# Two-layer gated attention block: which engine issues the transfers of the negated maxima's rows

## The chip, the cores and the metric

The kernel runs on one core of a Trainium2 chip. The time is the device time of one execution in microseconds, and less is better. The core has five engines that run side by side: TensorE (PE in the profile, its weight loads PEld), VectorE (DVE), ScalarE (ACT), GpSimd (POOL) and SyncE (SP). They meet only through semaphores. A transfer (DMA) is issued by an instruction in the queue of one engine; the issue takes that engine's queue some time (rows with SPq or ACTq), and the data land later.

## The reference

For each of 32 batch elements (256 rows of 256 values, and a context of 120 rows of 512) the reference computes four gated residual steps:

```python
x = x + tanh(g_xattn[0]) * attention(layernorm(x), ctx, w_qkv, w_proj, b_proj)
x = x + tanh(g_ffn[0])   * ternary_linear(layernorm(x), weight, bias)
x = x + tanh(g_xattn[1]) * depool(layernorm(x), ctx, lens, W_in, b_in, g_res, g_init)
x = x + tanh(g_ffn[1])   * int8_linear(layernorm(x), rhs)

# attention: 16 heads of 16 values; keys and values are the context's 120 rows, then the 256 rows of x
attn = softmax(einsum('bhnd,bhmd->bhnm', q * scale, k))
out  = einsum('bhnm,bhmd->bhnd', attn, v)
```

The change lies in the attention of the first step.

## The kernel before

The program has two parts. The first, up to about 890 us, is the attention, one batch element after the other. The second, from about 920 us, takes the elements through the other three steps; the change does not touch it.

**The scores are computed twice.** The first time they stand with the queries down the partitions (L686, into the two banks `ms_ps`), and VectorE takes the negated maximum of each row (L926, into `neg`). The second time they are transposed, with the keys down the partitions (L676, into the three banks `st_ps`), so that ScalarE can take the exponentials (L1016, `exp(u)`, into `probs`) and TensorE can multiply them by the values at once (L701). In the transposed scores the maximum has to be subtracted along the free axis. That is done inside the matmul. `q6` and `k6` hold 96 partitions of queries and keys, both split into three bfloat16 parts and stacked in six slots of 16 partitions, and in partitions 96 to 98 three more rows: in `k6` ones, in `q6` the negated maxima, also split into three parts.

**How the three rows are made.** The heads are in two groups of eight, m = 0 and m = 1. When VectorE has all the maxima of a group, GpSimd splits them into `negp` (L529 to L535, `split_neg`). TensorE transposes them into the bank `aux` (L742, the jobs "neg0" and "neg1"). ScalarE copies them to `negT` (L1023, `neg_rows`). Then a transfer of 12 KB carries the 24 rows of `negT` (3 parts x 8 heads) to partitions 96 to 98 of `q6`. Before the change SyncE issues it (L443 for m = 1, L460 for m = 0), when ScalarE's copy is over. The first transposed scores of a group wait for it (L672: `d_neg`).

**The order within an iteration.** Each engine runs the same loop over b, an iteration for each batch element, with 24 steps u (HS = 24). All engines' orders are written out by hand: the table `JOBS` says at which u TensorE makes what, `AT` at which u ScalarE and VectorE come to each piece. At each u TensorE computes one transposed score block (two heads of 256 queries against 128 keys: two matmuls, here called score u), then one or two blocks of the first scores, then its job, if it has one. Score u goes to the bank u % 3, so it waits until `exp(u - 3)` has read it (L673). Scores 0 to 11 belong to the group m = 0, 12 to 23 to m = 1. In iteration b TensorE transposes neg1 of element b at u = 7, and neg0 of element b + 1 at u = 20. ScalarE makes the copy of neg1 ahead of `exp(7)`, and that of neg0 ahead of `exp(19)`. So the rows of m = 0 are wanted four scores later, at score 0 of the next iteration; those of m = 1 at score 12.

**SyncE's queue.** It is one queue in program order. In an iteration it issues: the m = 1 rows (L443), the load of x five elements ahead, the store of an input of the second part, the load of `plug`, twelve transfers that stack the parts of q and k of element b + 2, group 0 (L429 and L431 in `stack`, with a load of the context between them), the m = 0 rows (L460), a store of `powers`, and twelve stack transfers of group 1. Each waits for its own semaphore in that order.

ScalarE issues only six transfers of its own in the kernel before, all at the start: one load of x (L996) and five stack transfers (L1005).

Of the kernel before, what the change touches and what calls it, by code (L numbers as in the profile page):

```python
# [15 lines left out]
def flamingo_two_layers(  # L16
# [34 lines left out]
    KR = SLOTS * D  # L51
    KM = KR + 3
# [32 lines left out]
    with ExitStack() as ctx:  # L85
        def sb(name, shape, dt=F32):
            return ctx.enter_context(nc.sbuf_tensor(name, shape, dt))
# [4 lines left out]
        def sem(name):  # L92
            return ctx.enter_context(nc.semaphore(name))
# [31 lines left out]
        q6 = sb("q6", [P, 4, HU, S], BF16)  # L125
# [6 lines left out]
        neg = sb("neg", [P, 2, T, HU])  # L132
        negp = sb("negp", [P, 2, T, 3, HU], BF16)
        negT = sb("negT", [3 * HU, 2, S], BF16)
# [105 lines left out]
        d_neg = [sem(f"d_neg{i}") for i in range(4)]  # L240
# [65 lines left out]
        def wait(e, semaphore, value):  # L306

            if not isinstance(value, int) or value > 0:
                e.wait_ge(semaphore, value)

        def own_wait(e, semaphore, value):

            e.wait_ge(semaphore, value)
            if not isinstance(value, int):
                e.sem_inc(s_waits)

        def splits(B, m):

            return (B * 2 + m - 1) * 4

        def live(b):
            return not isinstance(b, int) or 0 <= b < NB
# [18 lines left out]
        def job_no(b, name):  # L341

            bank, at = JOBS[name][:2]
            mine = [(u, off) for m, u, _, off in JOBS.values() if m == bank]
            if isinstance(b, int):
                n = sum(live(i + off) for i in range(FIRST, b) for _, off in mine)
                return n + sum(live(b + off) for u, off in mine if u < at)
            return (b - LOOP0) * len(mine) + job_no(LOOP0, name)
# [5 lines left out]
        def wait_taken(e, b, name):  # L354

            e.wait_ge(s_free[JOBS[name][0]], job_no(b, name) + 1)
# [4 lines left out]
        def own_wait_taken(e, b, name):  # L361
            own_wait(e, s_free[JOBS[name][0]], job_no(b, name) + 1)
# [28 lines left out]
        def sync_attention(sp):  # L391

            sp.dma_start(st_qkv, w_qkv.rearrange("(o p) c -> p o c", p=P)).then_inc(d_qkv, 16)
            for dst, src in ((gates[:, 0:2], g_xattn.partition_broadcast(P)), (gates[:, 2:4], g_ffn.partition_broadcast(P))):
                sp.dma_start(dst, src).then_inc(d_gate, 16)
            sp.dma_start(lens_i[:, :], patch_lens).then_inc(d_lens, 16)
            sp.dma_start(cx[0:NP, 0, :], ctx_2048[0]).then_inc(d_cx[0], 16)
            sp.dma_start(xs[:, 1, :, :], x_rows[1]).then_inc(d_x[1], 16)
            for dst, src in (
                (bias_p[:, :], b_proj.partition_broadcast(P)),  # L400
                (bias_0[:, :], b_ternary.partition_broadcast(P)),
                (ginit[:, :], g_init[0:C].partition_broadcast(P)),
            ):
                sp.dma_start(dst, src).then_inc(d_bias, 16)
            sp.dma_start(st_proj, w_proj.rearrange("(o p) c -> p o c", p=P)).then_inc(d_proj, 16)
            for dst, src in (
                (u_in[NP:NP + 1, 0, :], b_in.rearrange("(o c) -> o c", o=1)),
                (u_in[NP:NP + 1, 1, :], b_in.rearrange("(o c) -> o c", o=1)),
            ):
                sp.dma_start(dst, src).then_inc(d_w, 16)  # L410
            for k in range(KT):
                sp.dma_start(gres_c[:, k:k + 1], g_res[k * P:(k + 1) * P].rearrange("(p o) -> p o", o=1)).then_inc(d_w, 16)
            sp.dma_start(cx[0:NP, 1, :], ctx_2048[1]).then_inc(d_cx[1], 16)

            def stack(B, par, m, between=None):

                r = 2 * par + m
                U = B * 2 + m
                wait(sp, s_st, (U - 3) * (HS // 2))
                for part, steps in ((0, 1), (1, 3), (2, 4)):  # L420
                    first = isinstance(B, int) and B * 2 + m == 0
                    if first:
                        sp.wait_ge(s_split0, steps)
                    else:
                        sp.wait_ge(s_split, splits(B, m) + steps)
                    for slot in range(SLOTS):
                        rows = slice(slot * D, slot * D + D)
                        if Q_PART[slot] == part:
                            sp.dma_start(q6[rows, r, :, :], parts[:, m, part, 0:S]).then_inc(d_stack[r], 16)  # L429
                        if K_PART[slot] == part and not (first and part < 2):  # L430
                            sp.dma_start(k6[rows, r, :, 0:KEYS], parts[:, m, part, S:FC]).then_inc(d_stack[r], 16)  # L431
                    if part == 0 and between:
                        between()

            def body(i, par):
                b, opp = i * 2 + par, 1 - par
                if isinstance(b, int) and b == NB - 1:
                    sp.wait_ge(s_st, (NB - 1) * HS)
                    for dst, src in ((st_in, w_in), (st_w1, w_int8), (st_w0, w_ternary)):
                        sp.dma_start(dst, src.rearrange("(o p) c -> p o c", p=P)).then_inc(d_row, 16)  # L440
                if live(b):
                    own_wait_taken(sp, b, "neg1")
                    sp.dma_start(q6[KR:KM, 2 * par + 1, :, :], negT[:, 1, :]).then_inc(d_neg[2 * par + 1], 16)  # L443
                if live(b + 5):
                    sp.wait_ge(s_stat0, (b + 4) * 4)
                    sp.dma_start(xs[:, b + 5, :, :], x_rows[b + 5]).then_inc(d_x[opp], 16)
                if live(b + 1):
                    own_wait(sp, s_u, (b + 1) * 4 + 4)
                    sp.dma_start(input_dram[b + 1], u_in[0:NP, opp, :]).then_inc(d_dep[opp], 16)
                if isinstance(b, int) and b == 0:  # L450
                    sp.wait_ge(s_plugs, 3)
                    sp.dma_start(plug_dram, plugs).then_inc(d_plugs, 16)
                    sp.wait_ge(d_plugs, 16)
                if live(b):
                    if live(b - 2):
                        sp.wait_ge(s_plug, b - 1)
                    sp.dma_start(plug[0:NP, par, :], plug_dram[b].partition_broadcast(NP)).then_inc(d_plug[par], 16)
                def rows_0():
                    own_wait_taken(sp, b, "neg0")
                    sp.dma_start(q6[KR:KM, 2 * opp, :, :], negT[:, 0, :]).then_inc(d_neg[2 * opp], 16)  # L460

                def load_cx():
                    own_wait(sp, s_vcx, b + 2)
                    sp.wait_ge(s_u, (b + 1) * 4 + 3)
                    sp.dma_start(cx[0:NP, opp, :], ctx_2048[b + 3]).then_inc(d_cx[opp], 16)

                if isinstance(b, int) and b == -1:
                    sp.wait_ge(s_counts, 2)
                    sp.dma_start(count_dram.rearrange("b (h l) -> h b l", l=HEX), counts_sb[:, :, :]).then_inc(d_counts, 16)
                    load_cx()  # L470
                    sp.wait_ge(d_counts, 16)
                    sp.dma_start(steps[:, 0, :], count_dram).then_inc(d_counts, 16)
                    rows_0()
                if live(b + 2):
                    stack(b + 2, par, 0, load_cx if live(b + 3) and live(b) else None)
                if live(b + 1) and live(b):
                    rows_0()
                if live(b - 1):
                    own_wait(sp, s_decay, b)
                    sp.dma_start(powers_dram[b - 1], gath[0:NP, opp, :]).then_inc(d_pow[opp], 16)  # L480
                if live(b + 2):
                    stack(b + 2, par, 1)

            iterations(sp, body)

        def pool_attention(pool):
# [508 lines left out]
        def scalar_attention(act):  # L995
# [14 lines left out]
            def body(i, par):  # L1010
                b, opp = i * 2 + par, 1 - par
# [6 lines left out]
                def neg_rows(B, iB, pB, m):  # L1018

                    wait_full(act, b, f"neg{m}")  # L1020
                    if live(B - 1):
                        act.wait_ge(d_neg[2 * (1 - pB) + m], (iB + (pB - 1) // 2) * 16 + 16)
                    act.copy(negT[:, m, :], aux[:, :].bitcast(BF16)[0:3 * HU, 0:S]).then_inc(s_free[1], 1)  # L1023

                def copy_o(B, g):
                    act.wait_ge(s_pv, (B * NG + g + 1) * NKT)
# [431 lines left out]
```

## Time and profile before

| | |
|---|---|
| time, median of 3 runs | 1109.1 us (1106.7 to 1109.81) |
| the profiled execution's own time | 1110.44 us |
| its span (first to last instruction) | 1108.6 us |
| TensorE busy | 1033.3 us, 93% |
| VectorE busy | 875.8 us, 79% |
| ScalarE busy | 798.8 us, 72% |
| GpSimd busy | 697.1 us, 63% |
| transfers q<-negT | 64, 12 KB each |

The busy times count an engine's own instructions, not waits and not the issuing of transfers. An engine that is busy for less than the span can still set the end, if others wait for it at the places where it is late. So the rows below are mostly of single places: who waits there, for whom, and how long.

### The profile page before, as it was taken

The page shows a single profiled execution, that of the slowest core. Times are in us where ns is not written, and L with a number is a line of the kernel's source. Part 1 is how long each engine was busy: PE and PEld are TensorE (multiplying, and loading weights), DVE is VectorE, ACT ScalarE, POOL GpSimd, SP SyncE. Part 2 cuts the span into 40 slices and gives each one's busy share as a digit, 9 for nine tenths or more (in the row PEclk, how much of TensorE's full clock was granted, in tenths as well). Part 3 has the DMA queues.
Part 4 walks back from the last instruction along what each step waited for, and adds up shares of the span by engine and source line. Part 5 has one row for each costly group of instructions (what it writes and reads, how often), then busy time and mean ns, then how long its engine had stood idle before and what let it go on. Part 6 is the DMA issues. An engine that isn't in the chain of part 4 may idle for free. (4 is left out here: it accounts for less than half of the span.)

```text
span 1108.6 us, 26277 instructions
## 1 busy us (share of the span) xinstructions
PE 1033.3 (93%) x8522; PEld 709.7 (64%) x8522; DVE 875.8 (79%) x2218; ACT 798.8 (72%) x1731; POOL 697.1 (63%) x1348
## 2 busy tenths in 40 slices
PE   4889999999999999999999999999999977999994
PEld 3456666666666666666666666666666545788873
DVE  6657778877877778877877888778877765899996
ACT  3367777777777777777777777777777746999983
POOL 6556666666666666666666666666666214677776
PEclk8689999999999999999999999999999996999997
DMA  7654444444444444444444444444443210223332
GB/s 149 94 111 106 113 107 108 107 107 104 105 104 105 104 107 116 107 105 104 109 105 107 109 111 116 106 107 109 98 97 91 77 32 20 73 93 110 95 107 81
DMA packets 159339, 111.30 MB, mean 100 GB/s; under 512 B 17698, under 2 KB 155364, under 8 KB 159204
## 3 DMA queue, kind: packets, MB, share of 16 engines
q1 hardware_dynamic: 158212, 108.89, 41.0%
q8 instruction: 69, 1.13, 0.5%
q10 hardware_dynamic: 992, 0.74, 0.4%
q14 instruction: 66, 0.54, 0.2%
HBM read 30.33 MB, written 16.32 MB: 42 GB/s over the span
## 5 line engine op out<-in xcount | busy, mean ns | idle before, releaser
L926 DVE TENSOR_REDUCE neg<-ms_ps 128x1 f32<-128x376 f32 x1024 | 527.2, 544 | 176.2 <-PE ms_ps L686 170.1
L1016 ACT ACTIVATE probs<-st_ps 128x512 f32<-128x512 f32 x768 | 443.2, 600 | 29.6 <-PE st_ps L676 26.2
L686 PE MATMUL ms_ps<-k,q 96*128 96x376 bf16 x1024 | 335.6, 329 | 10.5 <-DMA q<-parts 5.8
L676 PE MATMUL st_ps<-q,k 99*128 99x256 bf16 x1536 | 295.3, 274 | 14.2 <-DMA q<-negT 14.1
L676 PEld LDWEIGHTS st_ps<-q,k 99*128 99x128 bf16 x1536 | 132.8, 98 | 143.3 <-issue 41.9
L701 PE MATMUL pv_ps<-probs,v 128*32 128x256 f32 (+1 forms) x3072 | 194.5, 383 | 0.0
L724 PE MATMUL misc<-xnT,wqkvT 128*128 128x256 f32 x512 | 156.1, 388 | 1.8 <-DVE wqkvT L808 1.1
L686 PEld LDWEIGHTS ms_ps<-k,q 96*128 96x128 bf16 x1024 | 99.1, 97 | 70.4 <-DVE neg L926 43.4
L701 PEld LDWEIGHTS pv_ps<-probs,v 128*32 128x32 f32 (+1 forms) x3072 | 96.1, 110 | 55.9 <-issue 13.9
L546 POOL TENSOR_SCALAR parts<-qk 128x632 bf16<-128x632 f32 x63 | 45.2, 718 | 126.2 <-ACT qk L1084 126.2
L724 PEld LDWEIGHTS misc<-xnT,wqkvT 128*128 128x128 f32 x512 | 92.9, 196 | 6.8 <-ACT qk L1064 1.8
L1023 ACT COPY negT<-aux 24x256 bf16<-24x256 bf16 x64 | 22.9, 358 | 97.6 <-PE aux L742 97.6
L552 POOL TENSOR_TENSOR parts<-qk,parts 128x632 bf16<-128x632 f32 x63 | 88.1, 1399 | 5.3
L548 POOL TENSOR_TENSOR qk<-qk,parts 128x632 f32<-128x632 f32 x63 | 87.3, 1386 | 5.3
L529 POOL TENSOR_SCALAR negp<-neg 128x16 bf16<-128x16 f32 x64 | 13.1, 204 | 118.7 <-DVE neg L926 118.7
L732 PE MATMUL misc<-wprojT,attnT 128*128 128x256 f32 x256 | 77.5, 386 | 0.8 <-ACT attnT L1067 0.8
L727 PE MATMUL misc<-wqkvT,xnT 128*128 128x256 f32 x256 | 77.6, 384 | 0.0
L1238 PE MATMUL st_ps<-winT,probs 128*128 128x256 f32 x256 | 69.8, 395 | 8.2 <-ACT probs L1372 8.1
L1238 PEld LDWEIGHTS st_ps<-winT,probs 128*128 128x128 f32 x256 | 46.3, 191 | 19.2 <-ACT probs L1372 13.9
L1029 ACT COPY oT<-pv_ps 128x256 f32<-128x256 f32 x128 | 46.8, 366 | 9.7 <-PE pv_ps L701 9.5
L1084 ACT COPY qk<-misc 128x512 f32<-128x512 f32 x32 | 18.7, 585 | 43.0 <-PE misc L724 43.0
L748 PE MATMUL aux<-ident,oT 128*128 128x128 f32 x256 | 48.8, 272 | 0.6 <-ACT oT L1029 0.6
(201 smaller groups left out, 1754.9 us busy)
## 6 DMA issues: line engine op xcount, KB each, us to landing
k<-parts SPq DMA_DIRECT2D x379, 94.0 KB, 3.2
q<-parts SPq DMA_DIRECT2D x384, 64.0 KB, 3.0
out_dram<-xn SPq DMA_DIRECT2D x32, 256.0 KB, 2.2
xs<-in_x SPq DMA_DIRECT2D x31, 256.0 KB, 2.9
cx<-in_ctx SPq DMA_DIRECT2D x32, 240.0 KB, 3.8
recurrence_input<-u_in SPq DMA_DIRECT2D x32, 120.0 KB, 2.8
plug<-plugs SPq DMA_DIRECT2D x32, 120.0 KB, 3.4
powers<-gath SPq DMA_DIRECT2D x32, 120.0 KB, 2.0
```

Of the source, the lines that this page charges most:

```text
L548: pool.tensor_tensor(f, f, parts[:, m, 0, :], ALU.subtract).then_inc(s_split, 1)
L552: pool.tensor_tensor(parts[:, m, 2, :], f, parts[:, m, 1, :], ALU.subtract).then_inc(s_split, 1)
L676: mm = pe.matmul(st_ps[u % SR][:, j * S:(j + 1) * S], k6[0:KM, r, h, k * P:(k + 1) * P], q6[0:KM, r, h, :], start=True, stop=True)
L686: pe.matmul(ms_ps[t][:, 0:KEYS], q6[0:KR, r, h % HU, t * P:(t + 1) * P], k6[0:KR, r, h % HU, 0:KEYS], start=True, stop=True).then_inc(s_ms, 1)
L701: mm = pe.matmul(pv_ps[VW * j:VW * (j + 1), 0:S], v[0:rows, pB, k, HG * g + j, :], probs[0:rows, (2 * w + j // 2) % PR, j % 2 * S:(j % 2 + ...
L724: mm = pe.matmul(misc[:, x0 * S:(x0 + 1) * S], wqkvT[:, x1, at:at + P], xnT[:, par, x1, :], start=(x1 == 0), stop=(x1 == KT - 1), skip_gro ...
L727: mm = pe.matmul(misc[:, x0 * C:(x0 + 1) * C], xnT[:, opp, x1, x0 * P:(x0 + 1) * P], wqkvT[:, x1, 2 * C:3 * C], start=(x1 == 0), stop=(x1 ...
L732: mm = pe.matmul(misc[:, x0 * C:(x0 + 1) * C], attnT[:, x1, x0 * P:(x0 + 1) * P], wprojT[:, x1, :], start=(x1 == 0), stop=(x1 == KT - 1), ...
L748: mm = pe.transpose(aux[:, t * P:(t + 1) * P], oT[:, t * P:(t + 1) * P], ident[:, :])
L926: dve.tensor_reduce(neg[:, m, t, h % HU:h % HU + 1], ms_ps[t][:, 0:KEYS], AX.X, ALU.max, negate=True).then_inc(s_red, 1)
L1016: act.activation(probs[:, u % PR, :], st_ps[u % SR][:, :], ACT.Exp).then_inc(s_exp, 1)
L1238: pe.matmul(m1_ps[q][:, t * C:(t + 1) * C], yxT[:, k, t * P:(t + 1) * P], winT[:, k, :], start=(k == 0), stop=False)
```

## The change

The transfer of the rows moves from SyncE's queue to ScalarE's. In ScalarE's program it stands directly behind the copy that fills `negT`, and waits there for that copy's own semaphore. SyncE loses both transfers and the waits ahead of them. What is copied, what is transferred and the semaphores that TensorE waits for stay as they are.

```diff
@@ sync_attention, body
-                if live(b):
-                    own_wait_taken(sp, b, "neg1")
-                    sp.dma_start(q6[KR:KM, 2 * par + 1, :, :], negT[:, 1, :]).then_inc(d_neg[2 * par + 1], 16)
@@
-                def rows_0():
-                    own_wait_taken(sp, b, "neg0")
-                    sp.dma_start(q6[KR:KM, 2 * opp, :, :], negT[:, 0, :]).then_inc(d_neg[2 * opp], 16)
-
@@
-                    rows_0()
                 if live(b + 2):
                     stack(b + 2, par, 0, load_cx if live(b + 3) and live(b) else None)
-                if live(b + 1) and live(b):
-                    rows_0()
@@ scalar_attention, neg_rows
                     act.copy(negT[:, m, :], aux[:, :].bitcast(BF16)[0:3 * HU, 0:S]).then_inc(s_free[1], 1)
+                    wait_taken(act, b, f"neg{m}")
+                    act.dma_start(q6[KR:KM, 2 * pB + m, :, :], negT[:, m, :]).then_inc(d_neg[2 * pB + m], 16)
```

ScalarE's queue around the copy of neg0 (the first `negT` row) and up to the copy of V, in one iteration of the kernel before. `s_pv` and `s_st` are the semaphores of the values' product and of the transposed scores, `s_afull` that of a filled bank `aux`.

```order
L1087 ACTIVATE gath<-gath 120x256 [waits s_plug]
L1016 ACTIVATE probs<-st_ps 128x512 [waits s_pv,s_st] x2
L1023 COPY negT<-aux 24x256 [waits d_neg2,s_afull]
L1016 ACTIVATE probs<-st_ps 128x512 [waits s_pv,s_st]
L1029 COPY oT<-pv_ps 128x256 [waits s_afull,s_pv]
L1016 ACTIVATE probs<-st_ps 128x512 [waits s_pv,s_st] x3
L1098 COPY v<-misc 128x32x16 [waits s_vcx,s_mfull]
```

The same place in the changed kernel, whose line numbers are 8 to 10 lower here (the transfer is the new L1015):

```order
L1079 ACTIVATE gath<-gath 120x256 [waits s_plug]
L1006 ACTIVATE probs<-st_ps 128x512 [waits s_pv,s_st] x2
L1013 COPY negT<-aux 24x256 [waits d_neg2,s_afull]
L1015 DMA q<-negT 3x8x256 [waits s_afree]
L1006 ACTIVATE probs<-st_ps 128x512 [waits s_pv,s_st]
L1021 COPY oT<-pv_ps 128x256 [waits s_afull,s_pv]
L1006 ACTIVATE probs<-st_ps 128x512 [waits s_pv,s_st] x3
L1090 COPY v<-misc 128x32x16 [waits s_vcx,s_mfull]
```

One row is new. It waits for `s_afree`, which the copy ahead of it raises when it has ended. Five exps and two copies of the iteration's end now stand behind it. At the copy of neg1 the same row is added between the copy and `exp(7)`.

SyncE's queue before, from the last stack transfers of group 0 to the first of group 1, and on to the next iteration's head:

```order
L431 DMA k<-parts 16x8x376 [waits s_split]
L429 DMA q<-parts 16x8x256
L460 DMA q<-negT 3x8x256 [waits s_afree]
L480 DMA powers<-gath 120x256 [waits s_decay]
L429 DMA q<-parts 16x8x256 [waits s_split,s_st]
```

The same place in the changed kernel:

```order
L431 DMA k<-parts 16x8x376 [waits s_split]
L429 DMA q<-parts 16x8x256
L470 DMA powers<-gath 120x256 [waits s_decay]
L429 DMA q<-parts 16x8x256 [waits s_split,s_st]
```

The row of neg0 stood behind the group-0 stack and is gone; the one of neg1 (L443), at the head of the iteration, is gone in the same way.

## Rows read from the trace of the kernel before

**Rows 1.** Busy time of each engine in a stretch: PE, PEld, DVE, ACT, POOL, clock, DMA share, GB/s.
```profile
60.00:880.00 820.00, 804.03 (x7021) 534.08 (x7021) 648.27 (x1542) 609.45 (x1362) 522.83 (x959) 1.00 0.45 105
```

**Rows 2.** Waits of the whole kernel: engine, line, releaser; us, times, longest us.
```profile
PEld st_ps L676 <- DMA q<-negT: 24.3, 26, 2.0
...
PE st_ps L676 <- DMA q<-negT: 14.1, 22, 1.6
```

**Rows 3.** ScalarE in order of time, first-group copies: start, us, instruction, [idle before, releaser].
```profile
76.13 0.36 ACT L1023 COPY negT<-aux 24x256 bf16<-24x256 bf16 x1 [2.87 <-PE aux L742]
...
453.81 0.36 ACT L1023 COPY negT<-aux 24x256 bf16<-24x256 bf16 x1 [3.00 <-PE aux L742]
...
480.14 0.36 ACT L1023 COPY negT<-aux 24x256 bf16<-24x256 bf16 x1 [3.00 <-PE aux L742]
...
507.08 0.36 ACT L1023 COPY negT<-aux 24x256 bf16<-24x256 bf16 x1 [3.00 <-PE aux L742]
...
854.89 0.36 ACT L1023 COPY negT<-aux 24x256 bf16<-24x256 bf16 x1 [3.01 <-PE aux L742]
```

**Rows 4.** SyncE's issues in order of time, 453 to 485 us.
```profile
454.20 0.77 SPq L460 DMA_DIRECT2D q<-negT  x1
...
480.27 0.60 SPq L429 DMA_DIRECT2D q<-parts  x1
480.92 0.77 SPq L460 DMA_DIRECT2D q<-negT  x1
```

**Rows 5.** TensorE's matmuls in order of time, 453 to 485 us.
```profile
454.72 0.39 PE L676 MATMUL st_ps<-q,k 99*128 99x256 bf16 x2
...
456.74 0.38 PE L676 MATMUL st_ps<-q,k 99*128 99x256 bf16 x2
...
480.86 0.32 PE L686 MATMUL ms_ps<-k,q 96*128 96x376 bf16 x1
481.05 0.39 PE L676 MATMUL st_ps<-q,k 99*128 99x256 bf16 x2
...
483.80 0.39 PE L676 MATMUL st_ps<-q,k 99*128 99x256 bf16 x2 [0.57 <-DMA q<-negT]
```

**Rows 6.** Issues of L460, L1005, L429: count, ns min/median/max, first and last start.
```profile
L460 SPq DMA_DIRECT2D q<-negT x32: 762/768/843, 45.1 to 879.8; - x32
...
L1005 ACTq DMA_DIRECT2D k<-parts x5: 608/622/687, 18.8 to 21.4; - x5
...
L429 SPq DMA_DIRECT2D q<-parts x384: 562/598/2229, 17.6 to 864.4; - x192
```

**Rows 7.** SyncE's own waits: line, releaser; us, times, longest us.
```profile
SPq L443 <- ACT negT L1023: 70.5, 32, 7.0
...
SPq L460 <- ACT negT L1023: 17.8, 5, 12.2
```

**Rows 8.** ScalarE in order of time around its own stack transfers, 15 to 26 us.
```profile
19.27 0.58 ACT L1080 ACTIVATE xn<-xs,rn 128x256 f32<-128x256 f32 x1
19.50 2.57 ACTq L1005 DMA_DIRECT2D k<-parts  x4
22.17 0.71 ACT L1037 COPY cxp<-cx 120x128 f32<-120x128 f32 x2 [2.31 <-DVE parts L837]
```

**Rows 9.** ScalarE in order of time, the exp behind the copy at 480.14.
```profile
480.41 0.58 ACT L1016 ACTIVATE probs<-st_ps 128x512 f32<-128x512 f32 x1
```

**Rows 10.** ScalarE in order of time around a second-group copy, 465 to 471 us.
```profile
465.75 0.36 ACT L1023 COPY negT<-aux 24x256 bf16<-24x256 bf16 x1
466.00 0.60 ACT L1016 ACTIVATE probs<-st_ps 128x512 f32<-128x512 f32 x1
...
470.44 0.58 ACT L1084 COPY qk<-misc 128x512 f32<-128x512 f32 x1 [1.19 <-PE misc L724]
```

**Rows 11.** TensorE in order of time, score 10 of the same iteration.
```profile
468.23 0.38 PE L676 MATMUL st_ps<-q,k 99*128 99x256 bf16 x2
```

**Rows 12.** SyncE in order of time, its first stack transfers.
```profile
17.62 3.41 SPq L429 DMA_DIRECT2D q<-parts  x5
```

## The prediction

> **What bounds the kernel now.** I read the stretch table first, then the waits, then single iterations on one clock. Between 60 and 880 us, where the 32 batch elements go through attention, TensorE is busy 804 of 820 us at full granted clock [rows 1]: whatever holds it there comes back one for one at the end. Of what holds it, one wait touches this change: its transposed scores (L676) wait for the rows of the negated maxima, 14.1 us in 22 waits; its weight loads, which start earlier, show 24.3 us for the same [rows 2].
>
> The rows on their way, in one iteration. ScalarE copies the transposed maxima out of PSUM at 480.14 (0.36 us, so to 480.50) [rows 3]. SyncE is then still issuing a stack transfer, and comes to this one at 480.92 [rows 4]. TensorE is at the scores that need the rows 0.57 us before they have landed, and starts at 483.80 [rows 5]. The iteration before shows the other case: copy at 453.81, issue at 454.20, 0.03 us after the copy's end [rows 3, 4], and no wait listed for the scores at 456.74 [rows 5]. From the third last scores matmul of the iteration (call it score 22) to the first of the next (score 0) it is 2.02 us there (454.72 to 456.74) and 2.75 us in the other (481.05 to 483.80) [rows 5]. Only the distance from copy to issue differs much.
>
> Copy to copy, the iteration without the wait takes 26.33 us (453.81 to 480.14), the one with it 26.94 (480.14 to 507.08) [rows 3]: a hold of 0.73 us costs 0.61, and 0.12 comes back. From 76.13 to 854.89 there are 29 iterations in 778.76 us; at 26.33 each they would take 763.57. So the late rows cost 15.2 us in all, 0.5 an iteration. That is close to the 14.1 us of the waits, and it is the whole of what earlier rows can give.
>
> **What the change removes.** SyncE loses 64 issues of 0.77 us [rows 6] and two waits an iteration. Nobody gains by that except the rows themselves: SyncE already stands idle 70.5 us for the second group's copy [rows 7], and no other transfer of the loop is late enough to stand among the waits that I build on. I value the freed SyncE at 0; below and above, one microsecond either way. The rows of the first group now leave behind the copy in every iteration. Before, an issue 0.39 us after the copy's start made score 0 start 2.93 us after it (453.81 to 456.74), without a wait. The full 15.2 us are saved, if TensorE arrives as before.
>
> **What it adds, at the first group (neg0).** It doesn't arrive as before. ScalarE's queue stood: copy, exp, copy of the output, three exps. Now the transfer stands between the copy and that first exp (exp 19), and it waits for the copy's end. The exp cannot start under it. Step by step from the copy's start:
> - copy over at 0.36, as now; the wait lets go about 0.03 later, as on SyncE;
> - the issue itself. SyncE takes 0.768 us for this transfer in the median. ScalarE has five issues in the trace, of stack transfers, 0.622 in the median, against 0.598 for stack issues of SyncE [rows 6]. In that ratio (1.04) this one is 0.80 us on ScalarE;
> - the next ScalarE instruction starts 0.10 us behind the last issue (19.50 + 2.57 = 22.07, next 22.17) [rows 8].
> So exp 19 starts at 0.36 + 0.03 + 0.80 + 0.10 = 1.29 instead of 0.27 (480.41 - 480.14) [rows 3, 9]. It is 1.02 late; I take 1.0.
>
> Who waits for exp 19? There are three score banks, so score 22 needs exp 19. It ends at 480.99 now, and score 22 starts at 481.05. The matmul ahead of it started at 480.86 [rows 5, 9]. TensorE has no slack there: the full 1.0 us lands on it. From there to score 0 all is TensorE's own work, 2.02 us, so score 0 comes at 0.91 + 1.0 + 2.02 = 3.93 after the copy. The rows, issued at 0.39, needed at most 2.93 in the undisturbed iteration. They are not waited for any more, and the next bound is the exp.
>
> How much comes back? After a wait at score 0 it was 0.12. There VectorE had run ahead on maxima that TensorE had already given it. A wait two microseconds earlier holds VectorE's next inputs as well, so I count nothing back and keep 0.12 as the other end.
>
> **At the second group (neg1).** The same 1.0 us falls behind the copy at 465.75. Score 10 needs the exp behind it, which now starts 0.25 after the copy and would end near 467.6; score 10 starts at 468.23 [rows 10, 11]. After two more exps ScalarE stands idle 1.19 us until 470.44, so the delay is gone by then. The rows are wanted at score 12, past 470. This edit costs 0, hidden by TensorE's matmuls; the cover is 0.6 us, and each 0.1 us beyond it would cost 3 us over the kernel.
>
> **The sum.** 31 of the 32 first-group copies have an exp behind them (the first, at the fill, has none for several microseconds). 31 x 1.0 = +31.0; late rows gone, -15.2; SyncE and the second group 0. That is +15.8 us. The profiled execution took 1110.44 us (span 1108.6 and 1.8 around it), 1.3 above the median of 1109.1; on the median it gives 1125.
>
> Bounds of the unknown, ScalarE's hold. Low: issue 0.77 as on SyncE, next start 0.05 behind (the gap between two issues of SyncE, 480.87 to 480.92 [rows 4]), 0.12 back: 0.36 + 0.03 + 0.77 + 0.05 - 0.27 - 0.12 = 0.82, so 31 x 0.82 - 15.2 = +10.2, 1119. High: issue 0.687 / 0.598 x 0.768 = 0.88 (the longest of ScalarE's five [rows 6]), that gap of 0.05 more at the wait and at the next start: 0.36 + 0.08 + 0.88 + 0.15 - 0.27 = 1.20, so +22.0, 1131.
>
> **A rule against it, and the trace.** While SyncE issued five stack transfers in 3.41 us from 17.62, ScalarE issued four in 2.57 us from 19.50: 0.68 and 0.64 a piece, hardly above the 0.60 to 0.64 of SyncE alone [rows 6, 8, 12]. The Trainium skill (Perfetto Trace Analysis, DMA Instruction — HWDGE) says that the descriptor generator is shared and locked for exclusive use, and that the lock wait lies inside the profiled issue. By that ScalarE would stand behind SyncE's stack issues, which in the iteration at 480.14 run past the copy; the trace at the start shows little of it, yet the longest stack issue of SyncE is 2.23 us [rows 6]. As a mechanism it is the rival B below.
>
> The Trainium skill (DMA: Bandwidth & Descriptors, Anatomy of one DMA) gives about 50 ns to the sequencer's dispatch, on the GpSimd path. With that for the issue the hold would be 0.27 us and the sum -7 us; the five ScalarE rows of 0.6 us and more speak against it here.
>
> **Rivals.**
> - A, the issue doesn't hold ScalarE, faster. At the start a transfer goes out at 19.50 while an activation runs from 19.27 to 19.85 [rows 8]: issue and arithmetic can overlap. If exp 19 were handed over before the issue is through, only -15.2 remains: 1094. Against: the overlap there is with an activation ahead of the transfer. Here the one ahead must have ended, and the one behind comes later in the same queue. It decides where the hold is below 0.49 us. 8%.
> - B, the issues of two engines get in each other's way. SyncE stood idle for the first group's copy only 5 times of 32 [rows 7]: in the other 27 it was issuing something else when the copy ended, or had just done so. If ScalarE then stands half a stack issue (0.3 us) in those 27, +8: 1133; if a long one now and then too, or the second group's cover is used up, up to 1144. Against: the start of the kernel. 14%.
> - C, the exp late by half as much, or VectorE's and ScalarE's lead given back elsewhere in the iteration, so that both parts cancel: hold near 0.5, 31 x 0.5 - 15.2 = 0: 1109. For it: VectorE is busy 648 of the 820 us [rows 1] and could catch up in a wait; against it, of 0.73 us only 0.12 came back. 5%.
> - D, the transfer alone was worth more than shown, since landing from an empty queue is quicker than behind the stack transfers. For score 0 at 3.93 it makes no difference. No case of its own.
>
> **How the numbers follow.** The forecast, 1119 to 1131, has 70%; B 14%; A 8%; C 5%; 3% for slower by something unseen. The predicted time is 1125. The range, 1111 to 1136, leaves out A, C and the upper half of B. What a measurement here can tell from no change is about 0.3%, 3.3 us. Faster: A and a little of C, 0.09. Same: most of C and the lowest edge, 0.06. Slower: 0.85.
>
> **What would show it.** Right: ScalarE issue rows of about 0.8 us 0.03 to 0.1 us behind each copy; exp 19 some 1.3 us behind the copy's start; score 22 with a wait for ScalarE of about 1 us in all 31 iterations, some 30 us in the waits; the wait for the rows gone; copy to copy 27.3 us in nearly every iteration; score 10 without a wait; the stretch after 920 us unchanged. Wrong: score 22 at 0.91 behind the copy as before (A); issue rows spread between 0.8 and 1.5 us (B); less than 0.9 us between the 26.33 and the new shortest iteration (C); a wait at score 10, or one for the rows that still stands.

## The result, and the profile after

The changed kernel takes 1123.74 us in the median of four runs (1119.96 to 1124.52), the kernel before, on the same chip, 1107.98 us (four runs: the three of above and one of 1106.87). The ratio is 1.0134, 95% interval 1.0106 to 1.0163: it is slower, by 1.1% to 1.6%. The profiled execution took 1124.52 us, its span is 1122.7 us, 14.1 more than before.

ScalarE's copies of the first group, in order of time (start, us, instruction, idle time before it and what ended it), and what stands behind one of them:

```profile
74.25 0.36 ACT L1013 COPY negT<-aux 24x256 bf16<-24x256 bf16 x1 [2.86 <-PE aux L732]
...
456.78 0.36 ACT L1013 COPY negT<-aux 24x256 bf16<-24x256 bf16 x1 [3.00 <-PE aux L732]
457.17 0.75 ACTq L1015 DMA_DIRECT2D q<-negT  x1
458.03 0.60 ACT L1006 ACTIVATE probs<-st_ps 128x512 f32<-128x512 f32 x1 [0.89 <-ACT negT L1013]
...
484.11 0.36 ACT L1013 COPY negT<-aux 24x256 bf16<-24x256 bf16 x1 [3.00 <-PE aux L732]
...
866.75 0.36 ACT L1013 COPY negT<-aux 24x256 bf16<-24x256 bf16 x1 [3.00 <-PE aux L732]
```

The issue starts 0.39 us behind the copy's start, and exp 19 at 1.25 us instead of 0.27 [rows 3, 9]. From copy to copy it is 27.33 us (456.78 to 484.11) instead of 26.33 [rows 3].

TensorE's matmuls from the one ahead of score 22 to score 0, in the same iteration:

```profile
457.50 0.32 PE L676 MATMUL ms_ps<-k,q 96*128 96x376 bf16 x1
458.68 0.39 PE L666 MATMUL st_ps<-q,k 99*128 99x256 bf16 x2 [0.85 <-ACT probs L1006]
...
460.70 0.38 PE L666 MATMUL st_ps<-q,k 99*128 99x256 bf16 x2
```

Score 22 stood 0.19 us behind that matmul before (480.86 to 481.05 [rows 5]) and stands 1.18 behind it now. From score 22 to score 0 it is 2.02 us, TensorE's own work and nothing else, as in the undisturbed iteration of before. (Score 22 is the last but one of its iteration; the prediction calls it the third last.)

The waits of the whole kernel (engine, line, releaser; us in total, times, longest), in place of [rows 2]:

```profile
PEld st_ps L666 <- ACT probs L1006: 51.9, 61, 1.6
...
ACT probs L1006 <- ACT negT L1013: 26.8, 31, 0.9
PE st_ps L666 <- ACT probs L1006: 26.2, 31, 1.1
```

31 waits for the exp have come, and the wait for the rows has shrunk from 14.1 us in 22 times to this, in the view of the new transfer line (first row: count, ns min/median/max, first and last start; below it, who waited):

```profile
L1015 ACTq DMA_DIRECT2D q<-negT x64: 713/724/1311, 46.6 to 904.5; - x64
...
  PE st_ps L666: 0.9, 3
```

**Where the 14.1 us of the two traces come from.** Three stretches, bounded by the starts of first-group copies: the 29 iterations from the second to the 31st copy, the part ahead of them and the part behind. The steady part grew by 13.74 us (778.76 to 792.50). At 26.33 an iteration it would be 763.57, so it held 15.2 us of late rows before, and holds 28.9 us, 29 times 1.0, now. Of these, 28.2 are the hold, 0.97 in the mean; 0.7 are rows that are still late, in three iterations (the copies at 74.25, 484.11 and 538.92). The part ahead got 1.9 shorter (76.13 to 74.25). The part behind got 2.2 longer (1108.6 - 854.89 = 253.7 to 1122.7 - 866.75 = 255.95): two more holds. In the first of those, exp 19 starts 1.51 us behind the copy, with an issue of 0.72 us and idle time that the profile ascribes to no one. In e7 (below) the same copy shows the same 1.51, in e1 it does not. I have not found out why.

### The profile page after: what moved, and what is told of

It is laid out like the page before. It is cut to its first block and busy times, and to the rows that moved or that the text cites. A ratio compares the mean times of both kernels' runs of the same rounds, so it can differ in the third digit from the quotient of the medians.

```text
span 1122.7 us, 26277 instructions
## 1 busy us (share of the span) xinstructions
PE 1037.1 (92%) x8522; PEld 710.3 (63%) x8522; DVE 876.4 (78%) x2218; ACT 792.3 (71%) x1731; POOL 700.1 (62%) x1348
## 5 line engine op out<-in xcount | busy, mean ns | idle before, releaser
L1006 ACT ACTIVATE probs<-st_ps 128x512 f32<-128x512 f32 x768 | 438.8, 611 | 59.0 <-PE st_ps L666 29.6
L536 POOL TENSOR_SCALAR parts<-qk 128x632 bf16<-128x632 f32 x63 | 45.7, 726 | 124.5 <-ACT qk L1076 124.5
L540 POOL TENSOR_SCALAR parts<-qk 128x632 bf16<-128x632 f32 x63 | 45.6, 724 | 5.5
```

What stands on the lines that cost most here:

```text
L1006: act.activation(probs[:, u % PR, :], st_ps[u % SR][:, :], ACT.Exp).then_inc(s_exp, 1)
```

## The experiments

Each compares with the kernel before on the same chip, in the same series. The table gives for each profiled execution where the copies of the first group stand. "Lost" is the time from the second to the 31st copy, less 29 x 26.33. "Fill" is the time from the first to the second copy, in the start of the kernel, when the pipeline over the elements fills; the first copy itself stands between 42.56 and 47.21 us in these traces, in no order that the edits explain.

| kernel | rows issued by | median us | ratio (95%) | 2nd copy | 31st copy | lost | fill |
|---|---|---|---|---|---|---|---|
| before | SyncE | 1107.98 | | 76.13 | 854.89 | 15.2 | 31.4 |
| changed | ScalarE, ahead of the exp | 1123.74 | 1.0134 (1.0106 to 1.0163) | 74.25 | 866.75 | 28.9 | 28.0 |
| e1 | neg0 as changed, neg1 as before | 1122.98 | 1.0151 (1.0124 to 1.0178) | 72.66 | 865.06 | 28.8 | 26.3 |
| e2 | neg1 as changed, neg0 as before | 1107.07 | 1.0005 (0.9987 to 1.0023) | 76.58 | 852.36 | 12.2 | 30.5 |
| e3 | ScalarE, behind the exp | 1101.79 | 0.9949 (0.9931 to 0.9967) | 73.00 | 846.58 | 10.0 | 26.5 |
| e4 | SyncE, wait alone on ScalarE | 1112.45 | 1.0045 (1.0019 to 1.0071) | 77.61 | 856.98 | 15.8 | 30.4 |
| e5 | only the fill's by ScalarE | 1106.74 | 0.9986 (0.9972 to 1.0001) | 72.99 | 854.08 | 17.5 | 28.7 |
| e7 | as changed, transposes earlier | 1094.61 | 0.9884 (0.9866 to 0.9903) | 71.90 | 837.36 | 1.9 | 26.9 |
| e8 | as e3, transposes earlier | 1092.05 | 0.9853 (0.9838 to 0.9869) | 70.98 | 836.46 | 1.9 | 28.4 |
| e9 | SyncE, transposes earlier | 1108.60 | 1.0002 (0.9980 to 1.0024) | 75.16 | 850.61 | 11.9 | 30.7 |

The kernel before had a median of 1107.03 us beside e1 to e4 and of 1108.09 beside e5 to e9.

**Which of the two transfers costs: e1 and e2.** In e1 only the first group's transfer moved, in e2 only the second's; SyncE keeps its lines for the other group.

```diff
                     act.copy(negT[:, m, :], ...).then_inc(s_free[1], 1)
+                    if m == 0:          # e1; in e2: m == 1
+                        wait_taken(act, b, f"neg{m}")
+                        act.dma_start(q6[KR:KM, 2 * pB + m, :, :], negT[:, m, :]).then_inc(d_neg[2 * pB + m], 16)
```

> Only the first group's transfer (neg0) moves to ScalarE, directly behind its copy; SyncE keeps the second group's. My theory (the whole of the change's cost and gain is at neg0: exp 19 about 1 us late in 31 iterations, +31, late rows gone, -15, fill -2): the time of the changed kernel, about +15 us on the kernel before (1123), copy to copy 27.3 us, 31 waits of TensorE for ScalarE's exp at score 22. Rival (the second group's issue takes part, for instance over SyncE's freed queue or over ScalarE's load): clearly below the changed kernel, +5 to +11.

> Only the second group's transfer (neg1) moves to ScalarE; SyncE keeps the first group's. My theory: the delay of exp 7 is hidden (score 10 comes 0.6 us after it), so 0, within 2 us of the kernel before (1108), and the late rows of the first group still cost about 14 us in TensorE's waits. Rival: it is part of the cost, +4 to +10. Second rival: SyncE, freed of its wait at the head of the iteration, reaches the first group's rows earlier, -3 to -8.

e1 is as slow as the changed kernel, with the same waits:

```profile
ACT probs L1009 <- ACT negT L1016: 27.0, 31, 0.9
PE st_ps L669 <- ACT probs L1009: 26.0, 31, 0.9
```

e2 is as fast as the kernel before, and still waits for the rows of the first group:

```profile
PE st_ps L673 <- DMA q<-negT: 11.1, 21, 1.4
```

So the whole cost is the first group's. The second group's issue holds ScalarE just as long; here it is in the changed kernel, ScalarE first, and then TensorE's score 10 of that iteration:

```profile
469.72 0.35 ACT L1013 COPY negT<-aux 24x256 bf16<-24x256 bf16 x1
470.10 0.71 ACTq L1015 DMA_DIRECT2D q<-negT  x1
470.92 0.60 ACT L1006 ACTIVATE probs<-st_ps 128x512 f32<-128x512 f32 x1 [0.85 <-PE st_ps L666]
...
474.41 0.59 ACT L1076 COPY qk<-misc 128x512 f32<-128x512 f32 x1 [1.15 <-PE misc L714]
```

```profile
472.20 0.38 PE L666 MATMUL st_ps<-q,k 99*128 99x256 bf16 x2
```

The exp starts 1.20 us behind the copy instead of 0.25 and ends at 471.52, 0.68 us before score 10. ScalarE is idle 1.15 us before 474.41, as it was for 1.19 [rows 10]: the delay is gone by then. (The row of the exp names TensorE as releaser of its 0.85 us. The issue lies in just that time; an inferred releaser is no proof.)

**Which part of the hold: e4.** The wait alone was added, the transfers stayed with SyncE.

```diff
                     act.copy(negT[:, m, :], ...).then_inc(s_free[1], 1)
+                    wait_taken(act, b, f"neg{m}")
```

> The kernel before, with only the wait for the copy's end added on ScalarE behind each copy; SyncE issues both transfers as before. It parts the hold into its wait and its issue. My theory: exp 19 starts about 0.4 to 0.45 us behind the copy instead of 0.27, so score 22 comes 0.13 to 0.2 late in 31 iterations (+4 to +6), but the late rows are waited for that much less, so the time rises by only 0 to 3 us. Rival (the wait, not the issue, is the greater part of the hold): exp 19 at 0.7 us or later, +8 us or more.

```profile
455.57 0.36 ACT L1023 COPY negT<-aux 24x256 bf16<-24x256 bf16 x1 [3.00 <-PE aux L742]
455.96 0.60 ACT L1016 ACTIVATE probs<-st_ps 128x512 f32<-128x512 f32 x1
```

The exp starts 0.39 us behind the copy, 0.12 later than without the wait. So of the 0.98 us of the hold, 0.12 is the wait and 0.86 the issue with its 0.10 behind it. The rival is out. In the steady part the loss rises by 0.6 us only, since late rows cover most of it, as I expected. The median, though, is 5.0 us up (2.1 to 7.9), more than my 0 to 3. In the trace 1.5 us of it lie ahead of the second copy (the first is 2.5 us later already) and 2.0 behind the 31st, of which two waits make 0.3. For the rest I see no cause in the edit.

**Whether it is the issue, or its place: e3.** Both transfers stay with ScalarE and stand behind the exp that follows the copy.

```diff
                     if live(b):
                         exp(u)
+                    if u == AT["neg1"] + 0 and live(b):
+                        issue_rows(b, par, 1)
+                    if u == AT["neg0"] + 0 and live(b + 1):
+                        issue_rows(b + 1, opp, 0)
```

`issue_rows` holds the two new lines of the change.

> Both transfers on ScalarE, but each behind the exp that follows the copy (exp 19 and exp 7) and no longer ahead of it. My theory: the hold was exp 19's alone. It now starts 0.27 us behind the copy again; the issue starts 0.4 us behind the copy while exp 19 runs, and the next ScalarE work (copy of the output, then exp 20) comes about 0.5 us later than in the kernel before, which score 23 (2.11 us behind the copy) just bears. So the late rows' 15 us and the fill's 2 us are gained and nothing is paid: 1091 to 1095, copy to copy 26.4 us. Rival 1 (exp 20 is too late for score 23 by some tenths): 1096 to 1104. Rival 2 (the cost lies in the issue on ScalarE wherever it stands): as the changed kernel, 1120 to 1124.

It is faster than the kernel before, 0.9949 (0.9931 to 0.9967), and so 22 us below the changed kernel, with the same 64 issues on ScalarE. The rival that the issue costs wherever it stands is out. ScalarE in order of time, and TensorE's scores 22, 23 and 0:

```profile
685.89 0.36 ACT L1013 COPY negT<-aux 24x256 bf16<-24x256 bf16 x1 [3.00 <-PE aux L732]
686.16 0.58 ACT L1006 ACTIVATE probs<-st_ps 128x512 f32<-128x512 f32 x1
686.28 0.75 ACTq L1017 DMA_DIRECT2D q<-negT  x1
687.13 0.37 ACT L1023 COPY oT<-pv_ps 128x256 f32<-128x256 f32 x1 [0.39 <-issue]
```

```profile
686.79 0.39 PE L666 MATMUL st_ps<-q,k 99*128 99x256 bf16 x2
...
688.06 0.39 PE L666 MATMUL st_ps<-q,k 99*128 99x256 bf16 x2
...
689.70 0.39 PE L666 MATMUL st_ps<-q,k 99*128 99x256 bf16 x2 [0.66 <-DMA q<-negT]
```

In the kernel before, the copy of the output behind the exp, and score 23:

```profile
480.89 0.35 ACT L1029 COPY oT<-pv_ps 128x256 f32<-128x256 f32 x1
```

```profile
482.25 0.38 PE L676 MATMUL st_ps<-q,k 99*128 99x256 bf16 x2
```

The exp starts 0.27 us behind the copy again, and the issue runs under it. Score 22 is at 0.90 as in the kernel before, score 23 at 2.17 instead of 2.11. The 0.5 us that ScalarE's arithmetic loses (its next copy stands 1.24 us behind the first instead of 0.75) costs TensorE 0.03 to 0.06.

But 1101.8 is not the 1091 to 1095 that I expected, and neither is it my rival 1 in its mechanism. The last row shows what is missing: the rows are late again, though issued 0.39 us behind the copy in every iteration. Score 0 stands between 2.97 and 4.28 us behind the copy. The trace lists 7.5 us in 19 waits for it, and the steady part loses 10.0 us, of which about 1 is the 0.03 to 0.06 us in 29 iterations.

**Whether the slack can be made: e7, e8, e9.** TensorE makes the neg0 transposes ahead of score 20, and no longer behind it and a V product. The copy can start 0.9 us earlier. e7 is that and the change, e8 that and e3, e9 that in the kernel before.

```diff
                     first, *others = maxima_of(u)
+                    if u == JOBS["neg0"][1] and live(b + 1):
+                        make("neg0", 0, 1)
                     if live(b):
                         scores_t(u)
@@
-                        if at <= u < at + n and live(b + off):
+                        if at <= u < at + n and live(b + off) and name != "neg0":
```

> The changed kernel (transfer directly behind the copy, ahead of exp 19), but TensorE makes the neg0 transposes ahead of score 20 and not behind it and a V product: about 0.9 us earlier. Theory (the hold costs because TensorE has no slack between exp 19 and score 22, not because ScalarE issues): exp 19 now starts 1.24 us behind a copy that is 0.9 us earlier, so it is 0.05 late instead of 0.97, and the rows land before score 0 in nearly all iterations: 1092 to 1096, copy to copy 26.35 to 26.45. Rival (the issue costs ScalarE 0.85 us that TensorE pays wherever it stands): 1115 to 1124.

> e3 (issue behind exp 19 and exp 7) with the same early transposes. Theory: nothing is late at scores 22 and 23, and the rows, issued 0.5 us before the point at which the copy started till now, land before score 0 except in a few iterations: 1090 to 1093, 9 to 12 us below e3, copy to copy 26.33 nearly everywhere. Rival (what e3 lacks is not the landing of the rows but the 0.5 us that ScalarE loses): as e3, 1100 to 1103.

> The kernel before (SyncE issues both), with the early transposes alone. Theory: SyncE comes to the rows only when its stack transfers are out, so an earlier copy helps only in the iterations in which SyncE was there already: 1101 to 1106. Rival (the late rows are a matter of when the maxima are copied, SyncE's queue is no limit): as e8, 1090 to 1095.

e7 takes 1094.6 us with the very order on ScalarE that took 1123.7. In it, ScalarE, then TensorE's score 22:

```profile
388.45 0.36 ACT L1015 COPY negT<-aux 24x256 bf16<-24x256 bf16 x1 [1.97 <-PE aux L732]
388.84 0.75 ACTq L1017 DMA_DIRECT2D q<-negT  x1
389.70 0.60 ACT L1008 ACTIVATE probs<-st_ps 128x512 f32<-128x512 f32 x1 [0.89 <-PE st_ps L666]
```

```profile
390.35 0.39 PE L666 MATMUL st_ps<-q,k 99*128 99x256 bf16 x2
```

The exp starts 1.25 us behind the copy, as in the changed kernel, but score 22 comes at 1.90, where 1.70 is its place without the hold (in e8 below). It is 0.2 us late instead of 1.0, and from copy to copy nearly all iterations take 26.37 us, as in e8. So the hold costs what TensorE lacks in slack, and little else: e7 and e8 are 2.6 us apart.

e8 takes 1092.05 us, 1.5% below the kernel before (1.3% to 1.6%), and is the best version found. In e8, ScalarE, then TensorE's transposes and score 22:

```profile
387.42 0.36 ACT L1015 COPY negT<-aux 24x256 bf16<-24x256 bf16 x1 [1.97 <-PE aux L732]
387.69 0.58 ACT L1008 ACTIVATE probs<-st_ps 128x512 f32<-128x512 f32 x1
```

```profile
387.11 0.28 PE L732 MATMUL aux<-identb,negp 128*24 128x128 bf16 x2
387.32 0.39 PE L666 MATMUL st_ps<-q,k 99*128 99x256 bf16 x2
...
389.12 0.38 PE L666 MATMUL st_ps<-q,k 99*128 99x256 bf16 x2
```

ScalarE stood idle 1.97 us before the copy instead of 3.00, and score 22 comes 1.70 us behind the copy instead of 0.91. The wait for the rows is down to this:

```profile
  PEld st_ps L666: 5.3, 14
  PE st_ps L666: 0.4, 2
```

e9 is as fast as the kernel before: the earlier copy alone brings nothing, where I had expected 2 to 7 us. SyncE in order of time, around one of its issues of neg0 (the copy there started at 395.47):

```profile
394.78 2.19 SPq L431 DMA_DIRECT2D k<-parts  x2
397.01 0.60 SPq L429 DMA_DIRECT2D q<-parts  x1
397.65 0.77 SPq L460 DMA_DIRECT2D q<-negT  x1
```

SyncE reaches the rows 2.18 us behind the copy. It is busy with its stack transfers till then. Of the 31 copies behind the first, only the last found it free. The steady part still loses 11.9 us. So e8's gain needs both: a copy that is early, and a queue that is free when it ends. (e3, with the free queue alone, has a third of the gain.)

**What else the freed SyncE gives: e5.** Only the very first transfer went to ScalarE.

```diff
-                    rows_0()
                 if live(b + 2):
                     stack(b + 2, par, 0, ...)
@@ neg_rows, behind the copy
+                    if m == 0 and B == 0:
+                        wait_taken(act, b, f"neg{m}")
+                        act.dma_start(q6[KR:KM, 2 * pB + m, :, :], negT[:, m, :]).then_inc(d_neg[2 * pB + m], 16)
```

> The kernel before, with only the very first transfer of the rows (first group of element 0, at the fill) issued by ScalarE; SyncE has all the others. In the kernel before SyncE stood 12.2 us there with the first stack transfers queued behind. Theory: the fill gets 2 to 3 us shorter, as in the trace of the changed kernel (second copy at 74.25 instead of 76.13 us), and the rest is as before: -2 to -3 us (1104 to 1105). Rival: the fill's difference is the scatter of one execution: 0, within 1 us.

The median is 1.3 us down, the ratio 0.9986 (0.9972 to 1.0001): not told from no change. The traces tell more. From the first to the second copy it takes 31.4, 30.5, 30.4 and 30.7 us in the four kernels in which SyncE issues the first rows, and 28.0, 26.3, 26.5, 28.7, 26.9 and 28.4 us in the six in which ScalarE does. The two sets don't meet, and their means are 3.3 us apart. The reason stands in SyncE's rows, of e5 here. The first stack transfer of element 1, group 0, goes out at 43.38, before the first copy (44.25):

```profile
40.31 0.39 SPq L472 DMA_DIRECT2D xs<-counts  x1
43.38 0.57 SPq L429 DMA_DIRECT2D q<-parts  x1
```

In the kernel before it stands behind the rows of neg0, whose issue waits for the copy at 44.72:

```profile
45.11 0.84 SPq L460 DMA_DIRECT2D q<-negT  x1
45.99 0.59 SPq L429 DMA_DIRECT2D q<-parts  x1
```

That is 1.3 us behind the copy against 0.9 ahead of it. TensorE then waits for a stack (the kernel before, waits between 44 and 76 us):

```profile
PE ms_ps L686 <- DMA q<-parts: 2.9, 1, 2.9
```

The same wait is 2.4 to 2.6 us in the other three kernels in which SyncE issues the first rows. In the six others the view has no such row, but for 1.6 us in e8.

## Why the prediction came out right, and where its steps did not

**The time.** 1125 was predicted, range 1111 to 1136; 1123.74 was measured. The forecast's mechanism is the one that the runs show: exp 19 behind the issue, no slack at score 22, 31 times.

**The hold.** Forecast 1.0 us from 1.02. Measured 0.95 to 1.00 at exp 19 (1.22 to 1.27 less 0.27) and 0.96 to 1.01 at score 22, but for the copy at 866.75 (1.25 at both). The issue was put at 0.80 us by the ratio of stack issues and took 0.724 in the median, less than the 0.768 of SyncE for the same transfer [rows 6]: that ratio did not carry over to another shape. The 0.10 behind an issue [rows 8] was right. Nothing of the hold came back; the low bound's 0.12 was not needed.

**The second group.** 0, as forecast, by e2; the cover measured 0.68 us against the 0.6 of the text.

**The late rows.** Of the 15.2 us all but 0.7 are gone in the changed kernel, nearly as the sum has it, but the reason given for it missed, so that this term came out by luck. The step "the rows, issued at 0.39, needed at most 2.93" took one undisturbed iteration [rows 3 to 5] for the rule. e3 shows the rule: with every issue at 0.39, score 0 starts anything from 2.97 to 4.28 us behind the copy. The traces also hold each update of the semaphore that the transfer raises, and the last one is the landing; where score 0 waits in e3, it starts 0.05 us behind it. From the start of the issue the rows of the first group land after 2.18 to 3.85 us in e3, 2.93 in the median, and after 2.17 to 3.91, 2.80 in the median, in the changed kernel. In the kernel before it was 2.16 to 3.14, 2.34 in the median. So the rows go out earlier, but take longer to land: SyncE's other transfers are under way beside them (last section). The changed kernel escapes because the hold itself moves score 0 to 3.9. Not even always: the iteration at 484.11 waits 0.19 us for the rows. Had the hold been hidden, the gain would have been a third of 15.2 us, as in e3, where the steady part lost 10.0 us. So the 1094 of rival A was too fast: without the hold the rows would still have landed late, and e3's 1102 is what is left. It was there to see in the trace of before: of the eight iterations behind the fill with an issue 0.39 or 0.40 us behind the copy, three have a wait for the rows.

**The freed SyncE.** Valued at 0, one microsecond either way. In the traces it is about 3 us, at the fill. In the time of e5, which has this alone, it is 1.3 us in the median, between 3.1 less and 0.1 more, so how much of it reaches the end stays open. The row for it stood in [rows 7], the longest of SyncE's five waits for neg0, 12.2 us, and I read only the count. What was queued behind that wait was the stack that TensorE's next scores needed.

**The parts against the sum.** Forecast: 31 holds, +31.0, late rows -15.2, SyncE 0. Measured in the traces: holds of 28.2 in 29 iterations and 2.2 behind them, late rows -14.5, and -1.9 ahead of the second copy. With rounding that is 14.1 against 15.8. The two errors, a hold a little smaller and a fill that is shorter, pull the same way and are small beside the scatter of single executions.

**The rivals.** A fell, since exp 19 did not start before the issue was over. B, two issuing engines in each other's way, fell too. The Trainium skill (Perfetto Trace Analysis, DMA Instruction — HWDGE) says that the descriptor generator is locked for exclusive use while an issue is worked on. When ScalarE's issue of 0.75 us began at 457.17, SyncE was in the middle of one:

```profile
456.94 0.59 SPq L470 DMA_DIRECT2D powers<-gath  x1
```

The trace bears a lock of at most 0.03 us there, 0.75 against the median of 0.724. Only the first issue, at the fill, took 1.31 us, and likewise 1.31 to 1.37 in e1, e3, e5, e7 and e8; what holds that one was not tried. D expected a quicker landing from ScalarE's queue; it was slower, 2.80 us in the median instead of 2.34. The Trainium skill (DMA: Bandwidth & Descriptors, Anatomy of one DMA) gives about 50 ns to the dispatch on the GpSimd path. As the price of the issue that would have meant -7 us; +15.8 was measured.

## What to carry to other kernels

A transfer that is late in one engine's queue can be issued by the engine that makes its data. What matters then is not the moved transfer but the first instruction behind it, and whether the engine that waits for that one has slack. If it has none, put the issue one instruction further down, where it runs under arithmetic already handed over, or make the data earlier; e8 did both and turned +1.3% into -1.5%. When a wait is taken out of a queue, look at its longest single occurrence and at what stood behind that one, not only at the sum.

## What the runs showed of the hardware that I had not expected

- ScalarE's queue goes on to an issue while the activation ahead of it still runs (686.16 to 686.74, issue at 686.28), but the instruction behind the issue starts only 0.10 us after the issue's end (687.03 to 687.13).
- A transfer of 12 KB that is issued at once lands at very different times. In e3 all first-group issues start 0.39 us behind the copy, and score 0 follows 2.6 to 3.9 us behind the issue's start; the landings spread from 2.18 to 3.85. The Trainium skill (DMA: Bandwidth & Descriptors, Issuing engines are not separate DMA queues) says that issuing from several engines saves only issue time, since all share the same DMA engines; e3 agrees, its rows land no sooner on ScalarE's queue (2.93 us in the median, 2.34 in the kernel before).
- The landing goes with what else is under way, and at equal company not with the issuing engine. In the kernel before, SyncE waits idle for the copy of neg1, so that other transfers move only 25 KB (median) in the 2 us behind the issue of those rows; all 32 land after 2.16 to 2.27 us. In the changed kernel SyncE's queue runs on, 302 KB are moved in these 2 us, and the same rows land after 2.17 to 4.15 us, 3.20 in the median. Over all ten traces, with less than 50 KB in those 2 us, the medians are 2.17 us for ScalarE's issues (10) and 2.20 for SyncE's (151); with 150 to 200 KB they are 2.51 (30) and 2.50 (133). These are readings of traces; no experiment held the stack transfers back.
- These late rows may also carry part of the kernel's scatter from run to run; that is not shown. The steady part lost 15.2, 12.2 and 17.5 us in three executions in which SyncE issues the rows of neg0 (before, e2, e5), and e8, in which they are nearly hidden, ranges over 2.3 us in four runs. But the changed kernel, in which they are nearly hidden too, ranges over 4.6 us in four.
